# A gated recurrence on eight cores: VectorE's two products kept in PSUM, and projection matmuls moved behind the tanh sum

## The chip, the cores and the metric

The program runs on all 8 cores of one Trainium2 chip, each core with its own 16 of the 128 sequences, and no core talks to another. The time of a run is that of its slowest core, in microseconds of the device. The trace shows one profiled execution; unless something else is said, its rows are of core 1, the slowest.

## The reference

For every sequence of 64 steps with 256 features:

```
z  = sigmoid(x_t W_z + h U_z + v_z)        v_g = cond C_g + b_g, once
r  = sigmoid(x_t W_r + h U_r + v_r)
hh = tanh(x_t W + (r*h) U + v)
h  = (1 - z)*h + z*hh
y_t = x_t + h
```

`h` starts at zero. The steps depend on one another: each needs two matmul sums in a row, one over `h` and one over `r*h`.

## The kernel before

Everything lies transposed: 128 partitions are half of the 256 features, and a [128, 32] tile holds both halves (`NC` = 2) for the core's 16 sequences. So every elementwise operation of a step is one 128x32 instruction, and every product with a 256x256 matrix is four matmuls of 128x128 weights.

**Exact sums from halves.** `U` is split in fp16 parts `u_hi` and `u_lo`, and so are `h` (`h_hi`, `h_lo`) and `r*h` (`rh_hi`, `rh_lo`). The large half of each state is made from a guess. `rh_hi` is `r_guess * h_hi`, where `r_guess` is the sigmoid of a sum that has only `u_hi` times `h_hi`; `h_hi` is `s + q_guess` with `q_guess = z * hh_guess` and `hh_guess` from `u_hi` times `rh_hi`. The true values come later (`rh = r * h_old`, `q = z * hh`), and only the small rest, `rh_lo = rh - rh_hi` and `h_lo = q - (h_hi - s)`, has to pass through the last four matmuls of each sum. `s` is `keep * h_old` with `keep = 1 - z`.

**A step t, engine by engine** (each engine works through its own list in order):
- ScalarE: `r` (L524) into the PSUM bank `r_ps`, `keep` (L528), `z` (L529), `hh_guess` (L533), then the true `hh` (L544) into the bank `hh_ps`, then `r_guess` for the next step (L559). Every four steps, where t mod 4 is 2, it copies projected sums of four steps to the guess half of `r_ps` (before `hh`, L535 to L541) and of `hh_ps` (between `hh` and `r_guess`, L546 to L549); both are `seed_guess` (L488). In the steps 0, 1 and 3 of a chunk of 16 it seeds a bank of the next chunk (L474), and in step 13 it casts x (L466), each a 128x512 operation between `hh` and `r_guess`.
- VectorE: `rh`, `rh_lo` (`rh_low`, L629), `s`, `q_guess`, `h_hi`, `hi_less_s`, `q`, `h_lo`, `h_new`, `rh_hi` (L659 to L678). All are made by `combine`, so all carry L627 in the profile. Then, in some steps, `x_lo` (L685) and the output `y_sb` (L640).
- TensorE (L426 to L453): when `rh_hi` is there, the `hh_guess` sum (L332), then `u_hi` and `u_lo` times `rh_hi` (L324), then the first two projection matmuls that this step has to do for the next chunk (`project`, L354), then, when `rh_lo` is there, the four matmuls that complete the tanh sum (L316), then the step's other projection matmuls. When `h_hi` is there: the `r_guess` sum (L332), `u_hi` and `u_lo` times `h_hi` for R, the same two for Z, and when `h_lo` is there the four that complete R's sum (L316) and the four that complete Z's.

`FILLERS` deals the 36 projection matmuls of a chunk out over 15 steps, two or three to each; step 0 of a chunk and the last 16 steps have none. A step of the last 15 has one matmul of zeros in their place. Where two waits stand ahead of one instruction, the trace shows the second as an entry of the engine's queue of its own (DVEq L677 in the chain of waits, for the `wait_ge` on `r_guess_ready`).

PSUM has eight banks: six for the projected sums of two chunks (`pre`), and `r_ps` and `hh_ps`, each of 512 columns. Columns 0 to 31 of these hold `r` and `hh`, columns 256 to 511 the guess sums.

Of the kernel before, what the change touches and what calls it, by code (L numbers as in the profile page):

```python
# [23 lines left out]
ALU = mybir.AluOpType  # L24
# [3 lines left out]
F16 = mybir.dt.float16  # L28
# [35 lines left out]
def gated_recurrence(nc, x, small, u_all, w_all, c_all, out):  # L64
# [4 lines left out]
    with ExitStack() as ctx:  # L69
# [42 lines left out]
        z = sb("z", [P, NC, B])  # L112
        keep = sb("keep", [P, NC, B])
        r_guess, hh_guess = sb("r_guess", [P, NC, B]), sb("hh_guess", [P, NC, B])
        rh, rh_lo = sb("rh", [P, NC, B]), sb("rh_lo", [P, NC, B], F16)
        s, q, q_guess = sb("s", [P, NC, B]), sb("q", [P, NC, B]), sb("q_guess", [P, NC, B])
        hi_less_s = sb("hi_less_s", [P, NC, B])
        x_plus_s = sb("x_plus_s", [P, NC, B])

# [9 lines left out]
        hh_ps = pb("hh_ps", [P, 512])  # L129
        r = r_ps[:, 0:NC * B].rearrange("p (m b) -> p m b", m=NC)  # L130
        hh = hh_ps[:, 0:NC * B].rearrange("p (m b) -> p m b", m=NC)
        guess_half = {R: r_ps[:, 256:512], H: hh_ps[:, 256:512]}
        bound_ps = r_ps[:, 0:3]

# [176 lines left out]
        def _(pe):  # L311
# [114 lines left out]
            for t in range(1, T - 1):  # L426
                todo, products = FILLERS.get(t, (0, []))

                pe.wait_ge(rh_made, rh_hi_count(t))
                if t == 1 or t % GROUP == GROUP - 1:  # L430
                    pe.wait_ge(guess_seeded[H], min(1 + (t + 1) // GROUP, T // GROUP))
                times_u_guess(t, H, "rh_hi").then_inc(hh_guess_summed, 1)
                times_u_framed(t, H, u_hi, "rh_hi")
                times_u_framed(t, H, u_lo, "rh_hi")
                project(todo, products[:2])
                pe.wait_ge(rh_lo_ready, t)
                times_u(t, H, u_hi, rh_lo, last=True).then_inc(hh_summed, 1)
                project(todo, products[2:])
                if t > T - CHUNK:

                    zeros(FREE_LAST)

                if t == 1 or t % GROUP == GROUP - 2:
                    pe.wait_ge(guess_seeded[R], min(1 + (t + 2) // GROUP, T // GROUP))
                pe.wait_ge(h_made, h_hi_count(t))
                times_u_guess(t + 1, R, "h_hi").then_inc(r_guess_summed, 1)
                times_u_framed(t + 1, R, u_hi, "h_hi")
                times_u_framed(t + 1, R, u_lo, "h_hi")
                times_u_framed(t + 1, Z, u_hi, "h_hi")
                times_u_framed(t + 1, Z, u_lo, "h_hi")  # L450
                pe.wait_ge(h_lo_ready, t + 1)
                times_u(t + 1, R, u_hi, h_lo, last=True).then_inc(r_summed, 1)
                times_u_framed(t + 1, Z, u_hi, "h_lo").then_inc(z_summed, 1)  # L453

            pe.wait_ge(rh_made, rh_hi_count(T - 1))
# [6 lines left out]
        def _(act):  # L462
# [56 lines left out]
            for t in range(T):  # L519
                c, at = divmod(t, CHUNK)  # L520
                if t:

                    act.wait_ge(r_summed, t)
                    nc.scalar.activation(r, sums(t, R), ACT.Sigmoid, scale=back_r).then_inc(r_ready, 1)  # L524

                act.wait_ge(z_summed, t + 1)
                if t:
                    nc.scalar.activation(keep[:], sums(t, Z), ACT.Sigmoid, scale=minus_back_z).then_inc(gates_ready, 1)  # L528
                nc.scalar.activation(z[:], sums(t, Z), ACT.Sigmoid, scale=back_z).then_inc(gates_ready, 1)  # L529

                if 0 < t < T - 1:
                    act.wait_ge(hh_guess_summed, t)
                    nc.scalar.activation(hh_guess[:].rearrange("p m b -> p (m b)"), guess_sums(t, H), ACT.Tanh, scale=back_h).then_inc(gates_ready, 1)  # L533

                if t == 1 or t % GROUP == GROUP - 2 and t + GROUP < T:  # L535

                    act.wait_ge(rh_made, rh_count(t))
                    if t == 1:
                        seed_guess(0, R, skip=2)
                    else:  # L540
                        seed_guess(t // GROUP + 1, R)  # L541

                act.wait_ge(hh_summed, t + 1)
                nc.scalar.activation(hh, sums(t, H), ACT.Tanh, scale=back_h).then_inc(hh_ready, 1)  # L544

                if t == 0 or t % GROUP == GROUP - 2 and t + GROUP < T:  # L546

                    act.wait_ge(h_made, q_count(t))
                    seed_guess((t + GROUP - 1) // GROUP, H)  # L549
                if t == 0:  # L550
                    take_x_hi(1)
                if at == X_HI_STEP and c + 2 < CHUNKS:
                    take_x_hi(c + 2)
                if at in SEED_STEPS and c + 1 < CHUNKS:
                    seed(c + 1, SEED_STEPS[at])

                if 0 < t < T - 1:
                    act.wait_ge(r_guess_summed, t)
                    nc.scalar.activation(r_guess[:].rearrange("p m b -> p (m b)"), guess_sums(t + 1, R), ACT.Sigmoid,  # L559
                                         scale=back_r).then_inc(r_guess_ready, 1)  # L560

        @block.vector
        def _(dve):
# [64 lines left out]

            def rh_low(t):  # L629
                dve.wait_ge(r_ready, t)  # L630
                combine(rh[:], r, h_all[:, t - 1], ALU.mult).then_inc(rh_made, 1)
                dve.wait_ge(rh_made, rh_count(t))
                combine(rh_lo[:], rh[:], rh_hi[:], ALU.subtract).then_inc(rh_lo_ready, 1)

            def z_times(place, of_hh):
                return combine(place, z[:], of_hh, ALU.mult, scale=STATE)
# [6 lines left out]
            for t in range(T - 1):  # L643
                c, at = divmod(t, CHUNK)
                h_old, h_new = h_all[:, max(t - 1, 0)], h_all[:, t]
                if t == 0:
                    dve.wait_ge(gates_ready, z_count(0))
                    dve.wait_ge(hh_ready, 1)
                    z_times(h_hi[:], hh).then_inc(h_made, 1)
                    z_times(h_new, hh).then_inc(h_made, 1)  # L650
                    dve.wait_ge(h_made, q_count(0))
                    combine(h_lo[:], h_new, h_hi[:], ALU.subtract).then_inc(h_lo_ready, 1)
                    low_of_u(H)

                    dve.wait_ge(r_ready, 1)
                    combine(rh_hi[:], r, h_new, ALU.mult).then_inc(rh_made, 1)
                    continue

                rh_low(t)  # L659

                dve.wait_ge(gates_ready, keep_count(t))
                combine(s[:], keep[:], h_old, ALU.mult).then_inc(s_made, 1)
                dve.wait_ge(gates_ready, hh_guess_count(t))
                z_times(q_guess[:], hh_guess[:]).then_inc(s_made, 1)
                dve.wait_ge(s_made, q_guess_count(t))
                combine(h_hi[:], s[:], q_guess[:], ALU.add).then_inc(h_made, 1)
                dve.wait_ge(h_made, h_hi_count(t))
                combine(hi_less_s[:], h_hi[:], s[:], ALU.subtract).then_inc(h_made, 1)

                dve.wait_ge(hh_ready, t + 1)  # L670
                z_times(q[:], hh).then_inc(h_made, 1)
                dve.wait_ge(h_made, q_count(t))
                combine(h_lo[:], q[:], hi_less_s[:], ALU.subtract).then_inc(h_lo_ready, 1)
                combine(h_new, s[:], q[:], ALU.add).then_inc(h_made, 1)

                dve.wait_ge(h_made, h_count(t))
                dve.wait_ge(r_guess_ready, t)  # L677
                combine(rh_hi[:], r_guess[:], h_hi[:], ALU.mult).then_inc(rh_made, 1)  # L678

                if c + 1 < CHUNKS and at in X_LO_STEPS:  # L680
                    if at == X_LO_STEPS[0]:
                        dve.wait_ge(x_hi_ready, c + 2)
                    start = (c + 1) * CHUNK + X_LO_STEPS.index(at) * GROUP
                    part = slice(start, start + GROUP)
                    nc.vector.tensor_tensor(x_lo[:, part], x_sb[:, part], x_hi[:, part].bitcast(F32),  # L685
                                            ALU.subtract).then_inc(x_lo_ready[c + 1], 1)

                if t in GROUP_ENDS:
                    t0, n = GROUP_ENDS[t]
                    if t0 % CHUNK == 0:  # L690

                        dve.wait_ge(x_loaded[c], 16)
                    result(y_sb[:, t0:t0 + n], h_all[:, t0:t0 + n], x_sb[:, t0:t0 + n]).then_inc(y_ready, 1)
# [6 lines left out]
            dve.wait_ge(s_made, q_guess_count(t - 1) + 1)  # L700
            result(x_plus_s[:], s[:], x_sb[:, t]).then_inc(x_plus_s_ready, 1)
            dve.wait_ge(hh_ready, T)
            z_times(q[:], hh).then_inc(x_plus_s_ready, 1)
            dve.wait_ge(x_plus_s_ready, 2)
            result(y_sb[:, t], q[:], x_plus_s[:]).then_inc(y_ready, 1)


# [35 lines left out]
```

## Time and profile before

| | us |
|---|---|
| median of 3 runs | 152.11 (152.11 to 152.75) |
| the profiled execution | 152.5 |
| its span, core 1 | 150.6 |
| spans of the eight cores | 148.2 to 150.6 |
| PE busy | 134.0 (89%) |
| DVE busy | 114.4 (76%) |
| ACT busy | 75.8 (50%) |

The page's line of TensorE's clock reads 9 (90% or more of full speed) in every slice but the first few, which are the loading and splitting of the weights. The recurrence begins with the first `r` and fills the rest of the span. No engine is busy all the time in it, and each works on something that another waits for, so the busy shares do not name the bound: the steps have to be read one by one. A row of the timeline reads: start in us, duration, engine, line, operation, output<-inputs, shapes, count of merged instructions, and in brackets an idle time ahead of it with what ended it. VectorE and ScalarE instructions overlap: the next one can start while the one before is still being written.

### The profile page before, as it was taken

To read this page: it belongs to the slowest core of one execution; us is meant where nothing else is said; L and a number is where in the kernel's file an instruction comes from. 1 tells how busy PE (TensorE), PEld (TensorE's weight loads), DVE (VectorE), ACT (ScalarE), POOL (GpSimd) and SP (SyncE) were. 2 spreads that over 40 slices of the span, in tenths; PEclk is the share of its full clock that TensorE was granted. 3 is DMA by queue.
4 is the path that set the end of the run, shared out by engine and by line. 5 is a ranking of instruction groups with operands and counts; after the bars stand their busy time and mean duration, and the time that the engine had idled before them with its cause. 6 is when DMAs were issued, how large, how long until landed. Compare 5 with 4: busy or idle time off the path is not lost.

```text
span 150.6 us, 7218 instructions; the slowest of 8 cores (148.2 to 150.6 us)
## 1 busy us (share of the span) xinstructions
PE 134.0 (89%) x2967; PEld 111.2 (74%) x2967; DVE 114.4 (76%) x680; ACT 75.8 (50%) x430; POOL 3.6 (2%) x7
## 2 busy tenths in 40 slices
PE   7759999999999888999899899999998899998982
PEld 2358998778887777788788778778787676776761
DVE  0545547888787888888788888888787878788873
ACT  3024456645555566554546566454545454545441
POOL 1007000000000000000000000000000000000000
PEclk9975589999999999999999999999999999999998
DMA  5997000000000020000000110000000200000100
GB/s 150 188 302 257 13 0 4 9 4 0 4 4 0 7 74 0 4 7 0 7 4 0 45 34 0 7 4 2 4 4 4 72 4 0 4 4 0 61 4 17
DMA packets 2913, 4.94 MB, mean 33 GB/s; under 512 B 704, under 2 KB 832, under 8 KB 2880
## 3 DMA queue, kind: packets, MB, share of 16 engines
q1 hardware_dynamic: 2880, 4.48, 9.9%
q8 instruction: 23, 0.38, 1.1%
q14 instruction: 10, 0.08, 0.2%
HBM read 3.43 MB, written 1.05 MB: 30 GB/s over the span
## 4 chain that ended last, share of the span: by engine, by line
PE 50%; DVE 24%; ACT 12%; issue 6%; DMA 5%; SPq 1%; DVEq 0%
PE pre L324 16%; PE pre L316 9%; PE pre L354 9%; PE r_ps L332 8%; DVE frames L627 6%; DVE rh_lo L627 6%; DVE rh L627 6%; ACT r_ps L524 5%; DMA c_raw<-c 5%; PE pre L365 3%; PE hh_ps L332 3%; ACT pre L474 3%; DVE q_guess L627 3%; DVE s L627 2%; PE hh_ps L373 1%
## 5 line engine op out<-in xcount | busy, mean ns | idle before, releaser
L324 PE MATMUL pre<-frames,u_hi 128*128 128x48 f16 x1008 | 61.4, 183 | 0.0
L324 PE MATMUL pre<-frames,u_lo 128*128 128x48 f16 x756 | 45.2, 183 | 0.0
L324 PEld LDWEIGHTS pre<-frames,u_hi 128*128 128x128 f16 x1008 | 43.2, 96 | 0.1
L324 PEld LDWEIGHTS pre<-frames,u_lo 128*128 128x128 f16 x756 | 32.4, 96 | 0.0
L544 ACT ACTIVATE hh_ps<-pre 128x32 f32<-128x32 f32 x64 | 11.6, 182 | 26.9 <-PE pre L316 24.8
L332 PE MATMUL r_ps<-frames,u_hi 128*128 128x48 f16 x248 | 16.6, 185 | 5.3 <-DVE frames L627 4.1
L332 PEld LDWEIGHTS r_ps<-frames,u_hi 128*128 128x128 f16 x248 | 10.5, 96 | 13.8 <-DVE frames L627 7.5
L524 ACT ACTIVATE r_ps<-pre 128x32 f32<-128x32 f32 x63 | 11.5, 182 | 17.9 <-PE pre L316 17.9
L316 PE MATMUL pre<-rh_lo,u_hi 128*128 128x16 f16 x252 | 16.3, 173 | 3.0 <-DVE rh_lo L627 2.8
L332 PE MATMUL hh_ps<-frames,u_hi 128*128 128x48 f16 x248 | 16.9, 186 | 2.3 <-DVE frames L627 0.2
L627 DVE SCALAR_TENSOR_TENSOR rh<-r_ps,h_all 128x32 f32<-128x32 f32 x63 | 12.0, 190 | 6.8 <-ACT r_ps L524 4.3
L559 ACT ACTIVATE r_guess<-r_ps 128x32 f32<-128x32 f32 x62 | 12.4, 200 | 9.2 <-PE r_ps L332 9.2
L627 DVE SCALAR_TENSOR_TENSOR frames<-r_guess,frames 128x32 f16<-128x32 f32 x62 | 11.9, 192 | 5.7 <-ACT r_guess L559 4.4
L316 PE MATMUL pre<-frames,u_hi 128*128 128x16 f16 x252 | 16.1, 172 | 0.0
L316 PEld LDWEIGHTS pre<-rh_lo,u_hi 128*128 128x128 f16 x252 | 10.4, 97 | 7.4 <-DVE rh_lo L627 4.9
L332 PEld LDWEIGHTS hh_ps<-frames,u_hi 128*128 128x128 f16 x248 | 10.3, 96 | 7.3 <-DVE frames L627 5.1
L627 DVE SCALAR_TENSOR_TENSOR rh_lo<-rh,frames 128x32 f16<-128x32 f32 x63 | 12.1, 192 | 2.1
L627 DVE SCALAR_TENSOR_TENSOR frames<-q,hi_less_s 128x32 f16<-128x32 f32 x62 | 11.9, 192 | 2.1
L627 DVE SCALAR_TENSOR_TENSOR frames<-s,q_guess 128x32 f16<-128x32 f32 x62 | 11.9, 192 | 2.1
L627 DVE SCALAR_TENSOR_TENSOR hi_less_s<-frames,s 128x32 f32<-128x32 f16 x62 | 11.9, 192 | 2.1
L533 ACT ACTIVATE hh_guess<-hh_ps 128x32 f32<-128x32 f32 x62 | 12.3, 199 | 2.0 <-PE hh_ps L332 0.2
L529 ACT ACTIVATE z<-pre 128x32 f32<-128x32 f32 x64 | 12.3, 192 | 1.2 <-PE pre L354 1.2
(60 smaller groups left out, 201.6 us busy)
## 6 DMA issues: line engine op xcount, KB each, us to landing
x_sb<-x_t SPq DMA_DIRECT2D x4, 256.0 KB, 8.4
u_raw<-u SPq DMA_DIRECT2D x3, 256.0 KB, 3.4
c_raw<-c SPq DMA_DIRECT2D x3, 256.0 KB, 7.2
w_raw<-w SPq DMA_DIRECT2D x3, 256.0 KB, 9.1
out<-y_sb SPq DMA_DIRECT2D x3, 256.0 KB, 2.3
out<-y_sb SPq DMA_DIRECT2D x1, 192.0 KB, 2.2
out<-y_sb SPq DMA_DIRECT2D x1, 48.0 KB, 1.5
small_sb<-small SPq DMA_DIRECT2D x1, 19.0 KB, 5.5
```

Source lines behind the costliest of these rows:

```text
L316: mm = nc.tensor.matmul(sums(t, g)[:, m], weights[:, g, k, m * P:(m + 1) * P], moving[:, k], start=False, stop=last and k == NC - 1, skip_ ...
L324: mm = nc.tensor.matmul(out_wide, weights[:, g, k, m * P:(m + 1) * P], framed[name][:, k, part], start=False, stop=False, skip_group_check ...
L332: mm = nc.tensor.matmul(out_wide, u_hi[:, g, k, m * P:(m + 1) * P], framed[name][:, k, part], start=False, stop=False, skip_group_check=True)
L354: mm = nc.tensor.matmul(chunk_sums(c, g, m), weights[:, g, k, m * P:(m + 1) * P], chunk_of(moving, c)[:, :, k], start=False, stop=False, s ...
L365: return nc.tensor.matmul(bank[:], zero.to_broadcast([P, P]), zero.to_broadcast([P, 512]), start=True, stop=True)
L474: nc.scalar.copy(pre[c % 2][g][:].rearrange("p t m b -> p t (m b)"), v[:, g].rearrange("p m b -> p (m b)").unsqueeze(1).to_broadcast([P, C ...
L524: nc.scalar.activation(r, sums(t, R), ACT.Sigmoid, scale=back_r).then_inc(r_ready, 1)
L529: nc.scalar.activation(z[:], sums(t, Z), ACT.Sigmoid, scale=back_z).then_inc(gates_ready, 1)
L533: nc.scalar.activation(hh_guess[:].rearrange("p m b -> p (m b)"), guess_sums(t, H), ACT.Tanh, scale=back_h).then_inc(gates_ready, 1)
L544: nc.scalar.activation(hh, sums(t, H), ACT.Tanh, scale=back_h).then_inc(hh_ready, 1)
L559: nc.scalar.activation(r_guess[:].rearrange("p m b -> p (m b)"), guess_sums(t + 1, R), ACT.Sigmoid, scale=back_r).then_inc(r_guess_ready, 1)
L627: return nc.vector.scalar_tensor_tensor(out=place, in0=a, scalar=scale, in1=b, op0=ALU.mult, op1=op)
```

## The change

1. `rh` and `q` are no longer SBUF tiles. They are columns 32 to 63 of `r_ps` and of `hh_ps`. In each `combine` that has one PSUM operand, that operand is now the second (`rh`: `h_all` first, `r` second; `rh_lo` and `h_lo` are turned round with a scale of -1 and an add).
2. The TensorE program does one projection matmul ahead of the last four matmuls of the tanh sum instead of two; the others follow it. The four `u_lo` times `h_hi` matmuls of Z move behind the four that complete R's sum.
3. `seed_guess` for `hh_ps` moves behind `r_guess` and waits for `h_new` instead of `q` (step 0 keeps it where it was). `seed_guess` for `r_ps` waits for `rh_lo` instead of `rh`.

```diff
+        rh = r_ps[:, NC * B:2 * NC * B].rearrange("p (m b) -> p m b", m=NC)
+        q = hh_ps[:, NC * B:2 * NC * B].rearrange("p (m b) -> p m b", m=NC)
...
-                project(todo, products[:2])
+                project(todo, products[:1])
                 pe.wait_ge(rh_lo_ready, t)
                 times_u(t, H, u_hi, rh_lo, last=True).then_inc(hh_summed, 1)
-                project(todo, products[2:])
+                project(todo, products[1:])
...
                 times_u_framed(t + 1, Z, u_hi, "h_hi")
-                times_u_framed(t + 1, Z, u_lo, "h_hi")
                 pe.wait_ge(h_lo_ready, t + 1)
                 times_u(t + 1, R, u_hi, h_lo, last=True).then_inc(r_summed, 1)
+                times_u_framed(t + 1, Z, u_lo, "h_hi")
                 times_u_framed(t + 1, Z, u_hi, "h_lo").then_inc(z_summed, 1)
...
-                    act.wait_ge(rh_made, rh_count(t))
+                    act.wait_ge(rh_lo_ready, t)
...
-                if t == 0 or t % GROUP == GROUP - 2 and t + GROUP < T:
+                if t == 0:
 
                     act.wait_ge(h_made, q_count(t))
-                    seed_guess((t + GROUP - 1) // GROUP, H)
-                if t == 0:
+                    seed_guess(0, H)
                     take_x_hi(1)
...
+                if t % GROUP == GROUP - 2 and t + GROUP < T:
+                    act.wait_ge(h_made, h_count(t))
+                    seed_guess(t // GROUP + 1, H)
...
-                combine(rh[:], r, h_all[:, t - 1], ALU.mult).then_inc(rh_made, 1)
+                combine(rh, h_all[:, t - 1], r, ALU.mult).then_inc(rh_made, 1)
                 dve.wait_ge(rh_made, rh_count(t))
-                combine(rh_lo[:], rh[:], rh_hi[:], ALU.subtract).then_inc(rh_lo_ready, 1)
+                combine(rh_lo[:], rh_hi[:], rh, ALU.add, scale=-1.0).then_inc(rh_lo_ready, 1)
...
-                z_times(q[:], hh).then_inc(h_made, 1)
+                z_times(q, hh).then_inc(h_made, 1)
                 dve.wait_ge(h_made, q_count(t))
-                combine(h_lo[:], q[:], hi_less_s[:], ALU.subtract).then_inc(h_lo_ready, 1)
-                combine(h_new, s[:], q[:], ALU.add).then_inc(h_made, 1)
+                combine(h_lo[:], hi_less_s[:], q, ALU.add, scale=-1.0).then_inc(h_lo_ready, 1)
+                combine(h_new, s[:], q, ALU.add).then_inc(h_made, 1)
```

The last step reads `q` from PSUM in the same way.

## Rows read from the trace of the kernel before

**Rows 1.** The line of ScalarE's r (L524): count, durations in ns, first and last start
```profile
L524 ACT ACTIVATE r_ps<-pre x63: 182/182/182, 21.9 to 147.2; 128x32 f32<-128x32 f32 x63
```
**Rows 2.** Timeline of ScalarE, a step without extra work
```profile
71.06 0.18 ACT L524 ACTIVATE r_ps<-pre 128x32 f32<-128x32 f32 x1 [0.34 <-PE pre L316]
...
71.40 0.20 ACT L533 ACTIVATE hh_guess<-hh_ps 128x32 f32<-128x32 f32 x1
72.04 0.18 ACT L544 ACTIVATE hh_ps<-pre 128x32 f32<-128x32 f32 x1 [0.44 <-PE pre L316]
...
73.02 0.18 ACT L524 ACTIVATE r_ps<-pre 128x32 f32<-128x32 f32 x1 [0.34 <-PE pre L316]
```
**Rows 3.** Timeline of VectorE, the same step
```profile
71.27 0.19 DVE L627 SCALAR_TENSOR_TENSOR rh<-r_ps,h_all 128x32 f32<-128x32 f32 x1 [0.24 <-ACT r_ps L524]
71.50 0.19 DVE L627 SCALAR_TENSOR_TENSOR rh_lo<-rh,frames 128x32 f16<-128x32 f32 x1
...
71.70 0.18 DVE L627 SCALAR_TENSOR_TENSOR q_guess<-z,hh_guess 128x32 f32<-128x32 f32 x1
...
72.26 0.18 DVE L627 SCALAR_TENSOR_TENSOR q<-z,hh_ps 128x32 f32<-128x32 f32 x1
72.47 0.19 DVE L627 SCALAR_TENSOR_TENSOR frames<-q,hi_less_s 128x32 f16<-128x32 f32 x1
```
**Rows 4.** Timeline of TensorE, the same step
```profile
71.74 0.26 PE L316 MATMUL pre<-rh_lo,u_hi 128*128 128x16 f16 x4
72.17 0.27 PE L332 MATMUL r_ps<-frames,u_hi 128*128 128x48 f16 x4 [0.17 <-DVE frames L627]
...
72.72 0.26 PE L316 MATMUL pre<-frames,u_hi 128*128 128x16 f16 x4
```
**Rows 5.** Timeline of ScalarE, a step behind a 128x512 seed
```profile
86.25 0.58 ACT L474 COPY pre<-v 128x512 f32<-128x512 f32 x1
...
87.14 0.18 ACT L524 ACTIVATE r_ps<-pre 128x32 f32<-128x32 f32 x1 [0.18 <-PE pre L316]
...
87.62 0.20 ACT L533 ACTIVATE hh_guess<-hh_ps 128x32 f32<-128x32 f32 x1
88.26 0.18 ACT L544 ACTIVATE hh_ps<-pre 128x32 f32<-128x32 f32 x1 [0.43 <-PE pre L316]
...
89.23 0.18 ACT L524 ACTIVATE r_ps<-pre 128x32 f32<-128x32 f32 x1 [0.17 <-PE pre L316]
```
**Rows 6.** Timeline of TensorE, that step's projection and tanh sum
```profile
87.63 0.49 PE L354 MATMUL pre<-x_hi,w_hi 128*128 128x256 f32 x2
87.96 0.26 PE L316 MATMUL pre<-rh_lo,u_hi 128*128 128x16 f16 x4
```
**Rows 7.** Timeline, all engines: a step with t mod 4 = 2 and the next
```profile
74.23 0.26 PE L332 MATMUL r_ps<-frames,u_hi 128*128 128x48 f16 x4 [0.26 <-DVE frames L627]
74.44 0.25 ACT L488 COPY hh_ps<-pre 128x128 f32<-128x128 f32 x1 [0.25 <-DVE q L627]
74.55 0.18 DVE L627 SCALAR_TENSOR_TENSOR h_all<-s,q 128x32 f32<-128x32 f32 x1
75.01 0.18 ACT L524 ACTIVATE r_ps<-pre 128x32 f32<-128x32 f32 x1 [0.21 <-PE pre L316]
77.08 0.18 ACT L524 ACTIVATE r_ps<-pre 128x32 f32<-128x32 f32 x1 [0.40 <-PE pre L316]
```
**Rows 8.** Groups by line and form: busy us, mean ns of one, idle before, releaser
```profile
L528 ACT ACTIVATE keep<-pre 128x32 f32<-128x32 f32 x63 | 12.5, 198 | 0.1
L524 ACT ACTIVATE r_ps<-pre 128x32 f32<-128x32 f32 x63 | 11.5, 182 | 17.9 <-PE pre L316 17.9
L627 DVE SCALAR_TENSOR_TENSOR rh<-r_ps,h_all 128x32 f32<-128x32 f32 x63 | 12.0, 190 | 6.8 <-ACT r_ps L524 4.3
L627 DVE SCALAR_TENSOR_TENSOR q<-z,hh_ps 128x32 f32<-128x32 f32 x63 | 11.5, 183 | 0.2 <-ACT hh_ps L544 0.2
L640 DVE SCALAR_TENSOR_TENSOR y_sb<-h_all,x_sb 128x128 f32<-128x128 f32 x15 | 4.3, 284 | 0.0
```

More of the change, by code:

```diff
@@ L114, in gated_recurrence @@
         r_guess, hh_guess = sb("r_guess", [P, NC, B]), sb("hh_guess", [P, NC, B])
-        rh, rh_lo = sb("rh", [P, NC, B]), sb("rh_lo", [P, NC, B], F16)
-        s, q, q_guess = sb("s", [P, NC, B]), sb("q", [P, NC, B]), sb("q_guess", [P, NC, B])
+        rh_lo = sb("rh_lo", [P, NC, B], F16)
+        s, q_guess = sb("s", [P, NC, B]), sb("q_guess", [P, NC, B])
         hi_less_s = sb("hi_less_s", [P, NC, B])
@@ L702, in _ @@
             dve.wait_ge(hh_ready, T)
-            z_times(q[:], hh).then_inc(x_plus_s_ready, 1)
+            z_times(q, hh).then_inc(x_plus_s_ready, 1)
             dve.wait_ge(x_plus_s_ready, 2)
-            result(y_sb[:, t], q[:], x_plus_s[:]).then_inc(y_ready, 1)
+            result(y_sb[:, t], q, x_plus_s[:]).then_inc(y_ready, 1)
 def kernel(**inputs):
```

## Prediction, made before the changed kernel was run

> **What bounds the kernel now.** I first read the spans of the cores (148.2 to 150.6 us, so they differ mostly before the recurrence), then the line of ScalarE's `r`, one instruction per step. Its 63 starts run from 21.9 to 147.2 us [rows 1]: 62 steps take 125.3 us, 2.02 each. Everything that the change touches lies in these 125.3 us. The same starts in the timeline show steps of five kinds (t is the step whose `r` opens it):
>
> - 25 steps of 1.96 us, without extra work [rows 2];
> - 11 steps of 1.99, those with t mod 4 = 2 that are not counted below;
> - 10 steps with t mod 4 = 3: 7 of 2.06 [rows 7] and 3 of 2.01 (t = 51, 55, 59, which have no projection);
> - 15 steps of 2.10 [rows 5], t = 2, 3, 4, 14, 15, 17 to 20, 30, 31, 33 to 36;
> - the first, t = 1, 2.38.
>
> 25x1.963 + 11x1.991 + 7x2.062 + 3x2.006 + 15x2.096 + 2.376 = 125.25.
>
> **A short step is a chain of latencies.** Read rows 2 to 4 together, from `r` at 71.06: `rh` +0.21, `rh_lo` +0.44, its matmuls +0.68 (71.74), `hh` +0.98, `q` +1.20, `h_lo` +1.41, its matmuls +1.66 (72.72), next `r` +1.96 [rows 2 to 4]. Nothing in it waits for room on TensorE, with one near miss: R's and Z's twenty matmuls from 72.17 need 0.51 us and end at 72.69, just ahead of the four that start at 72.72 [rows 4].
>
> **A long step has one cause.** A 0.58 us seed at 86.25 stands ahead of `r_guess`, so `rh_hi` is late, so the `hh_guess` sum is late: `hh_guess` starts 0.48 us behind `r` instead of 0.34 [rows 5, 2]. TensorE then has 12 matmuls and two projections (0.33 us for the two) ahead of the `rh_lo` matmuls, which start 0.82 behind `r` instead of 0.68 [rows 6, 4]; `hh` follows at 1.12 instead of 0.98 [rows 5, 2]. `rh_lo` had been ready for 0.14 us. A step with t mod 4 = 3 is the same, milder: the seed of `hh_ps` at 74.44 holds `r_guess`, and the step from 75.01 to 77.08 takes 2.07 [rows 7].
>
> **Edit 2, one projection fewer ahead of the tanh sum.** One projection costs between 0.13 and 0.20 us there (the pair 0.33 [rows 6]). The lateness is 0.14, so the `rh_lo` matmuls start on time in nearly all long steps and `hh` is back at 0.98. But the long step does not become short: `q_guess` needs `hh_guess`. `hh_guess` at 0.48 gives its end at 0.68, `q_guess` 0.71; from `q_guess` to `q` VectorE needs 0.56 (71.70 to 72.26 [rows 3]), so `q` is at 1.27, not 1.20. Next bound, then: VectorE behind the guess, +0.07 us. The projection goes behind the tanh sum: 0.68 + 0.11 + 0.33 for two = 1.12, where the `r_guess` matmuls start at 1.11 [rows 4]. That costs 0.01 there and nothing on the chain, because edit 2's other half gives TensorE 0.10 us of room. Where only one follows it ends at 0.95, hidden.
>
> A long step's lateness also stops propagating. t = 2, 4, 18, 20, 34, 36 follow a step that is now late on VectorE, but whose `hh` is on time, so the seed starts early relative to the end of the step: with `hh` at 0.98, seed 0.09 later, `r_guess` 0.51 after that and the step 2.02 long, the next `hh_guess` falls to about 0.41. These six become short.
>
> **Z's `u_lo` behind R's last four.** It takes 0.10 us off what stands before R's sum. In short steps that is worth nothing (72.69 against 72.72). With t mod 4 = 2 the `r_guess` sum starts 1.21 behind `r` instead of 1.11, 74.23 against `r` at 73.02 [rows 7, 2, 4]; that 0.10 is a wait of its own ahead of it, and it costs 0.028 us per step. With 0.10 less work these 11 steps become short. The price: Z's sum is 0.10 later, so `keep`, `z` move from 0.11 and 0.21 to about 0.22 and 0.31, and `hh_guess` from 0.34 to 0.40 at least (ScalarE's starts are some 0.09 apart). It then ends at 0.60 and `q_guess` can start at 0.63 to 0.64; in the trace it starts at 0.64 [rows 2, 3]. So it is just hidden, and it is the next thing late.
>
> **Edit 3, the seed of `hh_ps`.** It waits for `h_new`, which starts at 74.55 and takes 0.18: seed at about 74.76 instead of 74.44, end at 75.01, exactly where the next `r` starts [rows 7]. TensorE's wait for it (L431) is the second of two, and such a wait delayed the `r_guess` sum by 0.10 more than a single one [rows 7, 4]. From the end of the seed to the first matmul I count 0.05 + 0.10 = 0.15 (the gap from a VectorE result to its matmul is 0.05: 71.50 + 0.19 to 71.74 [rows 3, 4]). So the `hh_guess` sum begins at 0.18 in every step with t mod 4 = 3, not at 0.03, and `hh_guess` at 0.49. `q` is then at 1.28: these 15 steps keep 0.08 us over a short one. For the 3 without projection that is a loss of about 0.04, for the others a gain. The seed of `r_ps` moves by one VectorE interval, 0.23 us, and ends near 0.93, ahead of 1.21 when TensorE wants it and of `hh` at 0.98: hidden.
>
> **Edit 1, PSUM operands.** Second-operand reads have a row: `q` reads `hh` from PSUM as second and takes 183 ns, `rh` reads `r` as first and takes 190 [rows 8]. So turning `rh` round takes 7 ns off the chain, and I cost the new reads of `rh` and `q` at nothing.
> The Trainium skill (VectorE: DVE Perf Modes, the section on the TRN2 errata) gives a VectorE operation 58 cycles beside its elements from SBUF and 120 from PSUM. By that each PSUM read would cost 65 ns more, an estimate from its figures; two more on the chain in 62 steps would be 8.1 us and the time about 157 in place of 149. The trace speaks against it with `q`'s 183 ns.
>
> The PSUM **write** by VectorE has no row. ScalarE's like pair: `keep` to SBUF 198 ns, `r` to PSUM 182, 16 less [rows 8]. Upper bound of a loss: one instruction now reads and writes the same bank, and if its 32 columns are read and written in turn, it costs 32 more element times. 128 columns take 284 and 32 take 183 [rows 8], 1.05 ns each, so 33 ns. I take a gain of 8 per write, half of ScalarE's, because the only measured difference has that sign.
> The Trainium skill (same page, Specifications) says that VectorE sits closer to SBUF and ScalarE closer to PSUM, which speaks against carrying ScalarE's sign over; for ScalarE the 16 ns agree with it, for VectorE's writes no run here shows it.
>
> On the chain there are two such writes, so a short step becomes 1.963 - 0.007 - 2x0.008 = 1.940.
>
> **The sum.** Steps after the change: 42 short at 1.940 = 81.5; 15 with t mod 4 = 3 at 1.96 - 0.015 + 0.08 = 2.026, 30.4; t = 14, 17, 30, 33 at 2.02, 8.1; t = 1 about 2.31 (less the projection ahead of it; VectorE binds after 0.05). Together 122.3 against 125.25: 3.0 us less, nearly all from TensorE's order (2.2 with PSUM writes at no gain), 0.8 from PSUM. The profiled execution had 152.5, so 149.5; against the median of the runs, 152.11, it is 149.1. The prologue up to 21.9 us is unchanged.
>
> **Rivals.**
>
> *PSUM writes are dearer (slower).* Place: `rh` to `rh_lo` and `q` to `h_lo`, twice in the chain of every step. Each 10 ns per write costs about 1.0 us in all. At 33 ns: 149.9 + 3.3 = 153.2. Break-even at 22 ns, slower by over 0.5% from about 30. For: no row of a VectorE write to PSUM, same bank read and written. Against: ScalarE's 16 ns the other way. Chance 0.14, half of it past 22 ns.
>
> *PSUM reads as second operand cost too.* Bounded by the first-operand price, 7 ns, twice: +0.9, 150.0. Chance 0.06, of it 0.02 for a price far above this one, which `q`'s row speaks against; at ten times the 7 ns the time would be near 158.
>
> *The gates' delay is not hidden.* If ScalarE needs 0.13 between `z` and `hh_guess` instead of 0.09 (the two start 0.13 apart where it waits for the sum), `hh_guess` is at 0.44, `q_guess` at 0.67, 0.035 late in 42 steps: +1.5, 150.6. Chance 0.13.
>
> *The late seed does not bite.* If TensorE's second wait costs nothing there, the 15 steps with t mod 4 = 3 are nearly short: 15x0.07 = 1.1 less, 148.0. Chance 0.12.
>
> *The projection order gives nothing*, because TensorE, 89% busy, is full and the moved matmuls delay `r_guess`: each long step keeps 2.10, and only PSUM's 0.8 and the 0.3 of the t mod 4 = 2 steps remain, 151.0. Against it: TensorE's idle 0.17 ahead of 72.17 [rows 4]. Chance 0.04.
>
> **How the numbers follow.** Forecast as it stands, 148.6 to 150.2: 0.51. The rivals above as given: 0.49. Range: down to the case without the seed's delay with PSUM writes 16 ns cheaper, 147.6; up to PSUM writes some 20 ns dearer, 152.0. A measurement of this kernel can tell about 0.5% (0.76 us) from no change: faster needs under 151.35, which all cases but most of the first rival's and the far end of the second's give. Faster 0.83, within 0.5% 0.08, slower 0.09.
>
> **What would show it.** `hh` 0.98 or less behind `r` in every step but the first; no step of 2.09 left; `keep` near 0.22 behind `r`; `hh_guess` at 0.49 in every fourth step and 0.40 in most; `rh` and `q` near 175 ns. The prediction is wrong if `rh` and `q` take 200 ns or more, or if `q_guess` waits for `hh_guess` in short steps.

## The result, and the profile after

| | before | after |
|---|---|---|
| median, us | 152.37 (152.11 to 152.75) | 150.84 (150.70 to 150.91) |
| ratio after / before | | 0.9895, 95% interval 0.9877 to 0.9912 |
| profiled execution / its span | 152.5 / 150.6 | 150.91 / 149.1 |
| recurrence, 62 steps | 125.25 | 123.58 |
| PE, DVE, ACT busy | 89%, 76%, 50% | 93%, 76%, 53% |
| share of PE in the chain of work that ended last | 50% | 77% |

The kernel got 1.5 us faster, 1.05%, where 3.0 us were forecast. The time lies inside the range on record (147.6 to 152.0), but outside the forecast's own 148.6 to 150.2, and the gain is half of what was forecast. (A fourth run of the kernel before moved its median from 152.11 to 152.37.) The gain lies in the recurrence: 1.67 us from the first `r` to the last, where 2.95 were forecast. The line of ScalarE's `r` (now L526) on core 2, the slowest, answers to [rows 1]:

```profile
L526 ACT ACTIVATE r_ps<-pre x63: 182/182/182, 22.1 to 145.7; 128x32 f32<-128x32 f32 x63
```

ScalarE's timeline of a short step (from 70.20), and further down a step with t mod 4 = 3 (from 74.14) with the seed ahead of it; it answers to [rows 2] and [rows 7]:

```profile
70.20 0.18 ACT L526 ACTIVATE r_ps<-pre 128x32 f32<-128x32 f32 x1 [0.33 <-PE pre L318]
70.42 0.20 ACT L530 ACTIVATE keep<-pre 128x32 f32<-128x32 f32 x1
...
70.58 0.20 ACT L535 ACTIVATE hh_guess<-hh_ps 128x32 f32<-128x32 f32 x1
71.18 0.18 ACT L546 ACTIVATE hh_ps<-pre 128x32 f32<-128x32 f32 x1 [0.39 <-PE pre L318]
...
72.17 0.18 ACT L526 ACTIVATE r_ps<-pre 128x32 f32<-128x32 f32 x1 [0.34 <-PE pre L318]
...
73.92 0.25 ACT L490 COPY hh_ps<-pre 128x128 f32<-128x128 f32 x1
74.14 0.18 ACT L526 ACTIVATE r_ps<-pre 128x32 f32<-128x32 f32 x1
...
74.61 0.20 ACT L535 ACTIVATE hh_guess<-hh_ps 128x32 f32<-128x32 f32 x1
75.13 0.18 ACT L546 ACTIVATE hh_ps<-pre 128x32 f32<-128x32 f32 x1 [0.32 <-PE pre L318]
...
76.17 0.18 ACT L526 ACTIVATE r_ps<-pre 128x32 f32<-128x32 f32 x1 [0.34 <-PE pre L318]
```

`hh` is 0.98 behind `r` in the short step and 0.99 in the long one; in 22 of the long steps of the kernel before it was 1.08 to 1.13. `keep` moved from 0.11 to 0.22 and `hh_guess` from 0.34 to 0.38. In the step from 74.14 the seed of `hh_ps` ended at 74.17, TensorE's sum for `hh_guess` began at 74.31, and `hh_guess` is at 0.47:

```profile
74.31 0.26 PE L334 MATMUL hh_ps<-frames,u_hi 128*128 128x48 f16 x4
```

That step takes 2.03, a short one 1.97. Put in kinds, from the starts of `r` in the timeline:

| steps | before | forecast | after |
|---|---|---|---|
| 25 without extra work | 1.963 | 1.940 | 1.970 |
| 11 with t mod 4 = 2 | 1.991 | 1.940 | 1.970 |
| 6 (t = 2, 4, 18, 20, 34, 36) | 2.100 | 1.940 | 1.972 |
| 15 with t mod 4 = 3 | 2.060 | 2.026 | 2.025 |
| 4 (t = 14, 17, 30, 33) | 2.096 | 2.02 | 2.032 |
| t = 1 | 2.376 | 2.31 | 2.330 |
| sum | 125.25 | 122.3 | 123.58 |

Every kind of long step came out within 0.02 us of the forecast. The short step did not: 42 x 0.030 = 1.3 us, the whole miss of the recurrence. (The profiled execution took 150.91 instead of 149.5 for this reason; against the 149.1 for the runs there is also the moved median.) VectorE's timeline of the short step answers to [rows 3]; its columns name `rh` by its bank, r_ps, and `q` by hh_ps:

```profile
70.41 0.20 DVE L631 SCALAR_TENSOR_TENSOR r_ps<-h_all,r_ps 128x32 f32<-128x32 f32 x1 [0.24 <-ACT r_ps L526]
70.64 0.19 DVE L631 SCALAR_TENSOR_TENSOR rh_lo<-frames,r_ps 128x32 f16<-128x32 f16 x1
...
70.85 0.18 DVE L631 SCALAR_TENSOR_TENSOR q_guess<-z,hh_guess 128x32 f32<-128x32 f32 x1
...
71.40 0.19 DVE L631 SCALAR_TENSOR_TENSOR hh_ps<-z,hh_ps 128x32 f32<-128x32 f32 x1
71.63 0.19 DVE L631 SCALAR_TENSOR_TENSOR frames<-hi_less_s,hh_ps 128x32 f16<-128x32 f32 x1
```

The groups by form (busy us, mean ns) of the four instructions, which answer to [rows 8]:

```profile
L631 DVE SCALAR_TENSOR_TENSOR r_ps<-h_all,r_ps 128x32 f32<-128x32 f32 x63 | 12.3, 196 | 7.7 <-ACT r_ps L526 6.6
L631 DVE SCALAR_TENSOR_TENSOR hh_ps<-z,hh_ps 128x32 f32<-128x32 f32 x63 | 11.9, 190 | 0.2 <-ACT hh_ps L546 0.2
...
L631 DVE SCALAR_TENSOR_TENSOR rh_lo<-frames,r_ps 128x32 f16<-128x32 f16 x63 | 11.7, 186 | 2.2
...
L631 DVE SCALAR_TENSOR_TENSOR frames<-hi_less_s,hh_ps 128x32 f16<-128x32 f32 x62 | 11.6, 187 | 2.1
```

`rh` and `q`, forecast at 175, take 196 and 190, more than before (190 and 183); `rh_lo` and `h_lo` take 186 and 187 instead of 192. So the durations of each pair add up to what they did: 382 against 382, 377 against 375. The step is still 0.007 longer than before (1.970 against 1.963), none of it ahead of `hh`, which is at 0.98 as it was.

### The profile page after: what moved, and what is told of

It is laid out like the page before. It is cut to its first block, busy times and chain, and to the rows that moved or that the text cites. A ratio compares the mean times of both kernels' runs of the same rounds, so it can differ in the third digit from the quotient of the medians.

```text
span 149.1 us, 7218 instructions; the slowest of 8 cores (147.1 to 149.1 us)
## 1 busy us (share of the span) xinstructions
PE 138.7 (93%) x2967; PEld 111.6 (75%) x2967; DVE 113.1 (76%) x680; ACT 78.9 (53%) x430; POOL 3.8 (3%) x7
## 3 DMA queue, kind: packets, MB, share of 16 engines
HBM read 3.43 MB, written 1.05 MB: 30 GB/s over the span
## 4 chain that ended last, share of the span: by engine, by line
PE 77%; DVE 9%; DMA 4%; ACT 4%; issue 2%; SPq 1%; DVEq 0%
PE pre L326 24%; PE pre L356 17%; PE pre L318 16%; PE r_ps L334 8%; PE hh_ps L334 6%; DMA c_raw<-c 4%; DVE r_ps L631 2%; PE pre L367 2%; PE hh_ps L375 2%; DVE rh_lo L631 2%; ACT r_ps L526 2%; DVE frames L631 2%; PE r_ps L375 1%; SPq L282 1%; ACT hh_ps L490 1%
## 5 line engine op out<-in xcount | busy, mean ns | idle before, releaser
L326 PE MATMUL pre<-frames,u_hi 128*128 128x48 f16 x1008 | 60.1, 183 | 0.0
L326 PE MATMUL pre<-frames,u_lo 128*128 128x48 f16 x756 | 48.8, 183 | 0.0
L326 PEld LDWEIGHTS pre<-frames,u_hi 128*128 128x128 f16 x1008 | 43.2, 96 | 0.0
L526 ACT ACTIVATE r_ps<-pre 128x32 f32<-128x32 f32 x63 | 11.5, 182 | 14.8 <-PE pre L318 14.8
L631 DVE SCALAR_TENSOR_TENSOR r_ps<-h_all,r_ps 128x32 f32<-128x32 f32 x63 | 12.3, 196 | 7.7 <-ACT r_ps L526 6.6
L356 PE MATMUL pre<-x_lo,w_hi 128*128 128x256 f32 x48 | 14.7, 353 | 0.0
L356 PE MATMUL pre<-x_hi,w_lo 128*128 128x256 f32 x48 | 14.0, 346 | 0.0
L530 ACT ACTIVATE keep<-pre 128x32 f32<-128x32 f32 x63 | 12.4, 197 | 2.2
L356 PE MATMUL pre<-x_hi,w_hi 128*128 128x256 f32 x48 | 13.5, 355 | 0.0
L318 PEld LDWEIGHTS pre<-frames,u_hi 128*128 128x128 f16 x252 | 10.4, 96 | 4.1
```

What stands on the lines that cost most here:

```text
L318: mm = nc.tensor.matmul(sums(t, g)[:, m], weights[:, g, k, m * P:(m + 1) * P], moving[:, k], start=False, stop=last and k == NC - 1, skip_ ...
L326: mm = nc.tensor.matmul(out_wide, weights[:, g, k, m * P:(m + 1) * P], framed[name][:, k, part], start=False, stop=False, skip_group_check ...
L356: mm = nc.tensor.matmul(chunk_sums(c, g, m), weights[:, g, k, m * P:(m + 1) * P], chunk_of(moving, c)[:, :, k], start=False, stop=False, s ...
L631: return nc.vector.scalar_tensor_tensor(out=place, in0=a, scalar=scale, in1=b, op0=ALU.mult, op1=op)
```

## The experiments

The times of the 62 steps below, and the rows shown, are those of the slowest core of each run's profile, from its first to its last `r`. Within one kernel the eight cores differ by under 0.2 us in this time, while their prologues differ by up to 3.8 us, so it tells kernels apart that the run times can't. It rests on one profiled execution of each kernel; the one repeat on hand, the unchanged recurrence of the first run below, has 125.29 against 125.25. Ratios are to the kernel before, which took 152.51 beside the first four runs and 152.84 beside the last four.

**What VectorE's operands cost by themselves.** The kernel before, with this behind its last output:

```diff
+            kinds = ((so[:], sa[:], sc[:]),
+                     (so[:], sa[:], pa),
+                     (so[:], pa, sa[:]),
+                     (so16[:], sa16[:], sa[:]),
+                     (so16[:], sa16[:], pa),
+                     (pa_out, sa[:], sc[:]),
+                     (pa_out, sa[:], pa),
+                     (pa_out, sa[:], pb_in))
+            for place, a, b in kinds:
+                for _ in range(6):
+                    after_all()
+                    combine(place, a, b, ALU.add).then_inc(bench, 1)
```

`pa` and `pa_out` are columns of r_ps, `pb_in` of hh_ps, all else is SBUF. TensorE and ScalarE have finished by then.

> The kernel before, with a row of VectorE instructions added behind its last output, when TensorE and ScalarE are done: the step's combine (128x32) in eight kinds of operands, six of each in a chain and four of each with an instruction behind that waits for nothing. The output is the reference's. Theory (each write to PSUM is dearer, each read from PSUM as second operand a little cheaper): fp32 to SBUF from SBUF 184 ns; second operand from PSUM 180 to 184; first operand from PSUM 190; written to PSUM 190 to 191 whatever is read, with the operand in the same bank or in the other; an fp16 result with its second operand from PSUM 186 to 188 against 192 from SBUF. Rival (one bank read and written by the same instruction is what costs): written to PSUM from SBUF operands or from the other bank 184 or less, and only the kind with one bank for both at 190 or more. Rival (a write to PSUM is free, and what made the 196 ns was something of the step, such as TensorE writing PSUM at the same time): all kinds within 184 to 186.

VectorE's timeline, each row six instructions in a chain, from the first start to the last end:

```profile
149.84 1.32 DVE L633 SCALAR_TENSOR_TENSOR so<-sa,sc 128x32 f32<-128x32 f32 x6
151.20 1.30 DVE L633 SCALAR_TENSOR_TENSOR so<-sa,r_ps 128x32 f32<-128x32 f32 x6
152.53 1.32 DVE L633 SCALAR_TENSOR_TENSOR so<-r_ps,sa 128x32 f32<-128x32 f32 x6
153.89 1.32 DVE L633 SCALAR_TENSOR_TENSOR so<-sa 128x32 f16<-128x32 f16 x6
155.24 1.29 DVE L633 SCALAR_TENSOR_TENSOR so<-sa,r_ps 128x32 f16<-128x32 f16 x6
156.57 1.37 DVE L633 SCALAR_TENSOR_TENSOR r_ps<-sa,sc 128x32 f32<-128x32 f32 x6
157.97 1.34 DVE L633 SCALAR_TENSOR_TENSOR r_ps<-sa,r_ps 128x32 f32<-128x32 f32 x6
159.34 1.34 DVE L633 SCALAR_TENSOR_TENSOR r_ps<-sa,hh_ps 128x32 f32<-128x32 f32 x6
```

And the groups of the same instructions by form, ten of each kind (the six and four more behind others), mean ns after the busy us. The first row has 32 more, which wait for nothing:

```profile
L633 DVE SCALAR_TENSOR_TENSOR so<-sa,sc 128x32 f32<-128x32 f32 x42 | 7.5, 186 | 0.3
...
L633 DVE SCALAR_TENSOR_TENSOR r_ps<-sa,sc 128x32 f32<-128x32 f32 x10 | 2.0, 199 | 0.3
...
L633 DVE SCALAR_TENSOR_TENSOR r_ps<-sa,r_ps 128x32 f32<-128x32 f32 x10 | 2.0, 196 | 0.3
L633 DVE SCALAR_TENSOR_TENSOR r_ps<-sa,hh_ps 128x32 f32<-128x32 f32 x10 | 2.0, 195 | 0.3
...
L633 DVE SCALAR_TENSOR_TENSOR so<-r_ps,sa 128x32 f32<-128x32 f32 x10 | 1.9, 192 | 0.3
L633 DVE SCALAR_TENSOR_TENSOR so<-sa,r_ps 128x32 f32<-128x32 f32 x10 | 1.9, 188 | 0.3
L633 DVE SCALAR_TENSOR_TENSOR so<-sa,r_ps 128x32 f16<-128x32 f16 x10 | 1.9, 187 | 0.3
```

The prices add up. All operands in SBUF: 192 ns when the instruction waits for the one before (1.32 us for six is 5 x 0.226 + 0.19). Second operand from PSUM: 188, 4 less. First operand from PSUM: 192, no change. Result to PSUM: 199 from SBUF, 7 more; 195 to 196 with the second operand from PSUM. One bank for both or two: no difference, so the rival of a bank that is read and written in turn falls. The rival of a free write, slowed only by something else in the step, falls too: nothing else runs here. The theory's signs hold, but its base did not: I expected 184 for the all-SBUF kind, and so 190 to 191 for the writes that took 195 to 199. 184 is what an instruction takes that starts while the one before it still runs: of the 42 in the first row ten are waited ones at 192, so the other 32 take (42 x 186 - 10 x 192) / 32 = 184. Started on an idle engine or right behind a dependency it takes 192. The prediction made the same mistake, and it comes back below.

**PSUM taken out of the change.** `rh` and `q` in SBUF, everything else as changed.

```diff
-        rh_lo = sb("rh_lo", [P, NC, B], F16)
-        s, q_guess = sb("s", [P, NC, B]), sb("q_guess", [P, NC, B])
+        rh, rh_lo = sb("rh", [P, NC, B]), sb("rh_lo", [P, NC, B], F16)
+        s, q, q_guess = sb("s", [P, NC, B]), sb("q", [P, NC, B]), sb("q_guess", [P, NC, B])
...
-        rh = r_ps[:, NC * B:2 * NC * B].rearrange("p (m b) -> p m b", m=NC)
-        q = hh_ps[:, NC * B:2 * NC * B].rearrange("p (m b) -> p m b", m=NC)
```

> The changed kernel with rh and q back in SBUF; the order of the operands, the matmul order and all waits as changed. Theory (the place in PSUM is a small loss): rh 184 ns instead of 196, q 183 instead of 190, rh_lo and h_lo back at 192; a short step 1.957 us instead of 1.970, so 42 x 0.013 = 0.55 us less: the 62 steps from 123.6 to 123.0. Rival (PSUM helps, the short steps are 7 ns longer through ScalarE's late gates): rh and q at 184, but a short step stays at 1.970 or gets longer, 123.6 to 124.5.

The line of `r`, and groups by form with the same columns as above:

```profile
L524 ACT ACTIVATE r_ps<-pre x63: 182/183/183, 22.3 to 145.6; 128x32 f32<-128x32 f32 x63
```

```profile
L629 DVE SCALAR_TENSOR_TENSOR rh_lo<-frames,rh 128x32 f16<-128x32 f16 x63 | 12.1, 192 | 2.2
...
L629 DVE SCALAR_TENSOR_TENSOR rh<-h_all,r_ps 128x32 f32<-128x32 f32 x63 | 11.8, 188 | 7.6 <-ACT r_ps L524 6.5
```

The second row, 188, is the price above for a waited instruction with its second operand from PSUM; 184 was expected. The short step is 1.961 on average over the 36 without a late start, 0.009 less than in the changed kernel, and the 62 steps take 123.3. The longer steps do not gain (2.026 for those with t mod 4 = 3, against 2.025). So the places in PSUM cost the change 0.3 us; the theory said 0.55. By run times the two can't be told apart (0.9855, interval 0.9801 to 0.9908, 150.46 us). The rival, that the gates' delay is what lengthens short steps, falls: `keep` is at 0.22 here too, and the step is 1.96.

**The old matmul order, the rest as changed.**

```diff
-                project(todo, products[:1])
+                project(todo, products[:2])
...
-                project(todo, products[1:])
+                project(todo, products[2:])
```

and Z's `u_lo` ahead of R's last four.

> The changed kernel with the old matmul order (two projections ahead of the tanh sum, Z's u_lo ahead of R's last four); PSUM places and moved seeds as changed. Theory (the whole gain is the order): short steps 1.970, steps behind a long ScalarE operation at 2.09 to 2.10 again, and the steps with t mod 4 = 3 now also at 2.10, since their guess sum starts 0.17 behind r and two projections stand ahead of the tanh sum: 62 steps 125.9 us, 0.6 slower than before. Rival (the later seed is a gain of its own): steps with t mod 4 = 3 at 2.03 or less, 124.8 or less in all.

```profile
L526 ACT ACTIVATE r_ps<-pre x63: 182/182/182, 21.9 to 147.3; 128x32 f32<-128x32 f32 x63
```

62 steps 125.4, 152.42 us, ratio 1.0005 (0.9977 to 1.0034): no gain is left. Neither size on record was met. The steps with t mod 4 = 3 took 2.06, not 2.10, nor 2.03: the step ahead of each is longer here (1.99 against 1.97), so the seed ends earlier against the next `r`, and the `hh_guess` sum starts 0.15 behind it, not the 0.17 of the changed kernel. What follows is firm all the same: without the order, PSUM and the moved seeds together bring nothing.

**One edit alone: one projection fewer ahead of the tanh sum, in the kernel before.**

> The kernel before with one edit: one projection matmul ahead of the tanh sum instead of two. Theory (this edit carries the gain): hh at 0.98 behind r in all steps but the first; short steps 1.963, t mod 4 = 2 at 1.99, t mod 4 = 3 at 2.00 to 2.01, steps behind a seed 2.03 to 2.06; 62 steps 123.6 to 123.8 us against 125.25, as fast as the whole change within 0.2 us. Rival (the order needs Z's u_lo moved too, as TensorE would be late for h_lo in the long steps): 124.3 or more.

ScalarE's timeline of the step that [rows 7] show, and the line of `r`:

```profile
L524 ACT ACTIVATE r_ps<-pre x63: 182/182/182, 22.1 to 145.6; 128x32 f32<-128x32 f32 x63
```

```profile
74.15 0.18 ACT L524 ACTIVATE r_ps<-pre 128x32 f32<-128x32 f32 x1 [0.21 <-PE pre L316]
...
74.61 0.20 ACT L533 ACTIVATE hh_guess<-hh_ps 128x32 f32<-128x32 f32 x1
75.14 0.18 ACT L544 ACTIVATE hh_ps<-pre 128x32 f32<-128x32 f32 x1 [0.33 <-PE pre L316]
...
76.16 0.18 ACT L524 ACTIVATE r_ps<-pre 128x32 f32<-128x32 f32 x1 [0.34 <-PE pre L316]
```

`hh` at 0.99, the step 2.01 instead of 2.07. 62 steps 123.6, ratio 0.989 (0.9834 to 0.9945), 150.73 us: two lines of the diff give all that the whole change gives. What the other edits gain and lose cancels: in the changed kernel the 11 steps with t mod 4 = 2 are 0.02 shorter than here (Z's `u_lo`), and the t mod 4 = 3 steps 0.02 longer (the later seed), the short ones 0.007 longer (PSUM) and those behind a long ScalarE operation 0.01 to 0.02 shorter.

**An earlier seed.** With `q` in SBUF its reader is no longer in the bank that the seed writes, so the seed can wait for `q` instead of `h_new`. On top of the run with SBUF:

```diff
-                    act.wait_ge(h_made, h_count(t))
+                    act.wait_ge(h_made, q_count(t))
                     seed_guess(t // GROUP + 1, H)
```

and the seed of r_ps waits for `rh` again.

> rh and q in SBUF, and so the seed of the hh_ps guess half (still behind r_guess) waits for q instead of h_new, the seed of r_ps for rh instead of rh_lo; else as the changed kernel. Theory (the steps with t mod 4 = 3 are 0.06 us long because TensorE's second wait, on the seed, ends last): the seed starts some 0.15 us earlier, rh_hi becomes the last release, the guess sum starts 0.09 behind r instead of 0.18, hh_guess near 0.39: these 15 steps at 1.965 instead of 2.025, 62 steps 122.4 us against 123.3 with the late seed. Rival (rh_hi itself is late there, behind r_guess): the guess sum still at 0.15 or more, 2.00 or longer, 123.0 or more.

The line of `r`, and ScalarE's timeline around a step with t mod 4 = 3, which starts at 74.39:

```profile
L524 ACT ACTIVATE r_ps<-pre x63: 182/182/182, 22.7 to 145.2; 128x32 f32<-128x32 f32 x63
```

```profile
74.39 0.18 ACT L524 ACTIVATE r_ps<-pre 128x32 f32<-128x32 f32 x1
...
74.78 0.20 ACT L533 ACTIVATE hh_guess<-hh_ps 128x32 f32<-128x32 f32 x1
...
76.34 0.18 ACT L524 ACTIVATE r_ps<-pre 128x32 f32<-128x32 f32 x1 [0.32 <-PE pre L316]
```

`hh_guess` at 0.39, the step 1.96; all 15 of them: 29.4 us instead of 30.4. The `hh_guess` sum starts 0.09 behind `r` there. 62 steps 122.5 (ratio 0.980, 0.973 to 0.987). The prediction's account of this step, that TensorE's wait on the seed ends last, is shown; how much of the delay comes from this wait being the second of two was not tried here, only at the `r_guess` sum below. Part is given back: t = 4, 20 and 36, behind steps that now are short, are 2.03 again.

**The two waits exchanged**, `h_hi` first and the seed second, ahead of the `r_guess` sum.

```diff
+                pe.wait_ge(h_made, h_hi_count(t))
                 if t == 1 or t % GROUP == GROUP - 2:
                     pe.wait_ge(guess_seeded[R], min(1 + (t + 2) // GROUP, T // GROUP))
-                pe.wait_ge(h_made, h_hi_count(t))
```

> The run e5_seed_early with TensorE's two waits ahead of the r_guess sum exchanged: h_hi first, the long finished seed second. Theory (of two waits the second runs on its own ahead of the matmul and costs 0.09 us if it ends last): in steps with t mod 4 = 2 the r_guess sum starts 1.12 behind r instead of 1.21, and the guess sum of the next step at 0.03; the time itself moves little, 0.0 to 0.1 us, as h_lo was the later one anyway. Rival (two waits cost the same in either order): the r_guess sum stays at 1.20 to 1.21.

TensorE's sum and ScalarE's `r` of a step with t mod 4 = 2, which answers to the first row of [rows 7]:

```profile
73.41 0.18 ACT L524 ACTIVATE r_ps<-pre 128x32 f32<-128x32 f32 x1 [0.34 <-PE pre L316]
```

```profile
74.53 0.27 PE L332 MATMUL r_ps<-frames,u_hi 128*128 128x48 f16 x4
```

1.12 behind `r` instead of 1.21, from the order of two lines. It stays off the path: 122.5 again, as expected.

**Z's `u_lo` back ahead of R's last four**, on top of that.

> The run e6_wait_swapped with Z's u_lo matmuls ahead of R's last four again, as before the change. Theory (that move pays only where the r_guess sum is late): short steps the same 1.962, those with t mod 4 = 2 too, since their sum is no longer late; only the some 10 steps behind a 128x512 ScalarE operation get 0.02 longer; 0.2 us in all. Rival (the move is worth 0.1 us in every step or half of them): 124 us or more for the 62 steps. Rival (it costs, through late gates): 122.3 or less.

62 steps 122.5, the same. The expected 0.2 did not come: in the steps that are still late `h_lo` is late as well, by the same guess, so the matmuls ahead of it still end in time (TensorE starts R's last four 1.73 to 1.74 behind `r` in the steps behind a seed in both kernels). The move pays only where the `r_guess` sum alone is late, which was the 0.09 of the wait.

**The long ScalarE operations cut in two.** On top of the exchanged waits, `seed` and `take_x_hi` do columns of 8 steps ahead of `r_guess` and the other 8 behind it.

```diff
                 if at in SEED_STEPS and c + 1 < CHUNKS:
-                    seed(c + 1, SEED_STEPS[at])
+                    seed(c + 1, SEED_STEPS[at], 0 if t else None)
...
+                    if at in SEED_STEPS and c + 1 < CHUNKS:
+                        seed(c + 1, SEED_STEPS[at], 1)
```

> The run e6_wait_swapped with each 128x512 operation of ScalarE inside the steps (seeds of a bank, cast of x) cut in two of 128x256, one ahead of r_guess and one behind it. Theory (what is left of long steps is r_guess held up by them): r_guess at 1.43 behind r in those steps too, no step behind them above 1.97, all 61 steps at 1.962: 62 steps 122.0 us, some 3.3 less than before, the time near 149. Rival (the second half holds up the next r or the gates): steps of 2.0 appear where the halves are, 122.4 or more.

The line of `r`, and ScalarE's timeline of a step with a seed:

```profile
L533 ACT ACTIVATE r_ps<-pre x63: 182/182/182, 21.7 to 143.6; 128x32 f32<-128x32 f32 x63
```

```profile
84.81 0.18 ACT L533 ACTIVATE r_ps<-pre 128x32 f32<-128x32 f32 x1
...
85.89 0.37 ACT L481 COPY pre<-v 128x256 f32<-128x256 f32 x1
86.26 0.20 ACT L567 ACTIVATE r_guess<-r_ps 128x32 f32<-128x32 f32 x1
86.35 0.38 ACT L481 COPY pre<-v 128x256 f32<-128x256 f32 x1
86.78 0.18 ACT L533 ACTIVATE r_ps<-pre 128x32 f32<-128x32 f32 x1
...
88.73 0.18 ACT L533 ACTIVATE r_ps<-pre 128x32 f32<-128x32 f32 x1 [0.17 <-PE pre L316]
```

No long step is left but the first: 62 steps 121.9, ratio to before 0.9766 (0.9698 to 0.9834), 149.45 us. It is the fastest kernel of this study, 1.7 us of recurrence ahead of the changed kernel, and its `rh` and `q` lie in SBUF; only the order of the operands is left of edit 1.

## Why the prediction missed half of the gain

- **The bound.** Held. A short step is a chain of latencies, and in a long one the tanh sum waited behind two projections.
- **One projection fewer.** Held, and the single-edit run shows it alone: `hh` back at 0.98 to 0.99, and the next bound as named, VectorE behind the guess. The six steps said to become short did in the changed kernel (1.972). Of the 2.2 us that the prediction puts down to the order, 62 x 0.007 = 0.4 are the turned operands; the 1.8 that remain compare with 1.7 for the one edit alone.
- **Z's `u_lo`.** Held where forecast: 11 steps from 1.991 to 1.970, as short as the short ones, and the gates at 0.22 and `hh_guess` at 0.38 stayed hidden (`q_guess` still at 0.65). ScalarE started `hh_guess` 0.08 behind `z`, not the 0.09 assumed.
- **The late seed.** The mechanism held: the `hh_guess` sum at 0.17, `hh_guess` at 0.47 against 0.49, and the experiment with the earlier seed takes the delay away. That the 15 steps met their time, 2.025 against 2.026, is luck. The forecast was 0.08 over a short step of 1.945; measured are 0.055 over one of 1.970, and the two errors cancel. The same holds for the four steps at 2.032 (0.08 over a short step forecast, 0.06 measured).
- **PSUM operands. This is the step that failed**, in two terms. The write: "I take a gain of 8 per write, half of ScalarE's" measured as a loss of 7 (199 against 192). ScalarE's 16 ns do not carry over in sign; the 33 ns of one bank read and written in turn are refuted, the same 195 to 196 come with two banks. The reversal: "turning `rh` round takes 7 ns off the chain" compared two rows that differ in more than the operand. `rh` starts on an idle engine, `q` 0.11 behind an instruction that still runs, and that alone is worth 8 ns; the operand's place is worth 4, and `rh` went only from 190 to 188 by it. The readers gained 4 to 6 that I had at nothing. In the short step: reversal forecast -0.007, measured -0.002 (1.963 to 1.961, in the run with `rh` and `q` in SBUF, which has the moved matmuls and seeds too); places in PSUM forecast -0.016, measured +0.009. Together -0.023 forecast and +0.007 measured. 42 short steps x 0.030 are 1.3 us, and the sum over all steps missed by 123.58 - 122.3 = 1.3.

Of the rivals, the seed that does not bite falls, and so do the gates' delay that shows, the dearer second-operand read (188 against 192) and the TensorE too full for the new order. The one with dearer writes came nearest. With its own sum, 149.9 and 1.0 us for each 10 ns, 7 ns gives 150.6, and 150.84 was measured. It had 0.14, the forecast 0.51. It has the sign of the write right, but not the whole account: it gives the readers no gain and keeps the 7 ns of the reversal, and these two errors offset each other. Neither sign named for being wrong appeared: `rh` and `q` took 196 and 190, under 200, but far from the 175 hoped for. The lower end of the range, 147.6, does not follow from its own terms either: 148.0 less 0.8 for writes 8 ns cheaper still is 147.2.

The Trainium skill (VectorE: DVE Perf Modes, Specifications) says that VectorE sits closer to SBUF. The write's 7 ns agree with it, the second operand's 4 ns the other way do not; for the write it deserved more weight than another engine's row. The Trainium skill's 58 cycles from SBUF and 120 from PSUM (the same page, the section on the TRN2 errata) do not fit here: a PSUM second operand is 4 ns cheaper than an SBUF one, and the measurement decides.

## What to carry to other kernels

In a chain of small dependent instructions, find each kind of long step and ask what the sum that ends last stands behind: here one independent matmul moved behind it was worth the whole change. Compare two rows for an operand's price only if both start in the same way, on an idle engine or behind a running one; otherwise the difference is the start. Where a price has no row, a dozen instructions behind the last output measure it in one run.

## What the hardware showed that I had not expected

- VectorE, 128x32 with two tensor operands: 192 ns behind a dependency and 184 behind a running instruction; second operand from PSUM 4 less, first operand from PSUM no change, result to PSUM 7 to 8 more, one bank or two.
- A second wait ahead of TensorE's `r_guess` sum cost 0.09 us when it was the one that ended last and nothing when it had ended: 1.21 against 1.12 behind `r`, by the order of the two lines.
- TensorE's busy share rose from 89% to 93% and its share of the chain of work that ended last from 50% to 77%, with the same 2967 matmuls. Their places changed, not their number, so neither share told what the change was worth; the starts within the steps did.
